# VectorE's scans, value split and spill positions ahead of the moments of tiles 5 to 24, and those tiles' G spread further into the front

## The chip, the cores and the metric

The kernel runs on one core of a Trainium2 chip. The metric is the device time of one execution in microseconds, as the median of several runs. Engines are called by what they do: TensorE multiplies matrices (PE in the rows, PEld its weight loads), VectorE is DVE, ScalarE is ACT, GpSimd is POOL, and SyncE (SP) issues transfers.

## The reference, cut to what matters

There are 3125 nodes of 256 numbers and 50000 edges. A layer norm of x feeds a graph branch and an attention branch, and their sum goes through a mixture of eight experts.

```
xn  = layernorm(x)
gnn = relu(segment_sum(edge_weight * xn[dst], src) @ W_gnn)
x   = x + gnn + linear_attention(xn)
out = x + mixture_of_experts(layernorm(x))
```

The change concerns only what stands ahead of the segment sum. The kernel multiplies first and gathers afterwards: it makes G = xn @ W_gnn for all nodes, stores it as a table in DRAM, and later sums rows of that table edge by edge.

## The kernel before

The nodes are 25 tiles of 125 (`NT`, `T`). The edges lie as 128 lanes by 391 columns (`J`), in 17 windows (`NW`) of 23 columns (`COLS`). The first fifth of the kernel, called the front here, does two things that do not depend on each other.

**The slots.** Each edge is given a slot in a grid of 450 blocks of 128 edges, so that a block belongs to one tile. VectorE makes a `mask` of each tile (25 comparisons), runs a scan along it (`seen`, 25 instructions), splits the edge's values into bf16 fields (`vals`), and, once TensorE has counted the edges of each window in the matmul that reads `seen`, works out where spilled edges go (`spilled`, `spill_at`, `spill_b`). Then comes a loop over the 17 windows. In each, TensorE makes prefix sums in two halves ("prefix"), VectorE reduces them to a rank (`rank_f`, `spot_f`, `key`), builds one-hot lanes (`hot_lane`, "hot") and `fields` (six instructions, "field"), and TensorE places the edges by 23 + 8 matmuls ("place"), which ScalarE copies to `places`. After the loop VectorE reads `places` into `slot_col`, `slot_row` and `slot_w`, and the semaphore `slots_set` lets GpSimd's gathers begin.

**G.** x is loaded in two transfers, tiles 0 to 4 (`LN_SPLIT` = 5) and tiles 5 to 24. `moments(a, b, i)` on VectorE waits for transfer i and makes mean and reciprocal deviation of tiles a to b - 1 (`x_ready`). Per tile, ScalarE normalizes x in place; TensorE transposes it ("xturn"); ScalarE copies that to `xn_all`; TensorE multiplies with `wg_s` ("gee"); ScalarE copies the result to `g_out`; SyncE stores it to `table`. When the last tile is stored, SyncE writes zeros over a table called `extra` (8 transfers, 3.2 MB).

The order of both on TensorE, ScalarE, VectorE and SyncE comes from one list, `front()`. Each step has a place on a common scale on which a window is 10 long: prefix at 10w and 10w + 2, hot and field at 10w + 4, place at 10w + 15, xturn of tile t at -30 + 4.5t, gee 3 later. The list is sorted by that number. Each engine works through its own steps in this order and waits on semaphores; nothing overtakes on an engine. VectorE takes no part in xturn and gee, and its whole program ahead of the loop is written out by hand, `moments(LN_SPLIT, NT, 1)` between mask and scan.

GpSimd waits for all stores of G and for `slots_set` before its first gather. SyncE waits for the zeros and for `slots_set` before it loads what the next stage needs. Hence everything after the front starts from `slots_set`.

Of the kernel before, what the change touches and what calls it, by code (L numbers as in the profile page):

```python
# [17 lines left out]
F32, F32R, I32, U32, BF16 = mybir.dt.float32, mybir.dt.float32r, mybir.dt.int32, mybir.dt.uint32, mybir.dt.bfloat16  # L18
ALU = mybir.AluOpType
# [3 lines left out]
P = 128  # L23
N, D = 3125, 256
T = 125
NT = N // T
E = 50000
J = -(-E // P)
FULL = E // P
LAST = E - P * FULL  # L30
NW = 17
COLS = J // NW
LATE = 12
SPILL = 8
LN_SPLIT = 5
# [64 lines left out]
def front():  # L100


    at = []
    for w in range(NW):
        at.append((10 * w, 1, "prefix", w, 0))
        at.append((10 * w + 2, 1, "prefix", w, 1))
        at.append((10 * w + 4, 2, "hot", w, 0))
        at.append((10 * w + 4, 3, "field", w, 0))
        at.append((10 * w + 15, 4, "place", w, 0))
    for t in range(NT):  # L110
        at.append((-30 + 4.5 * t, 5, "xturn", t, 0))
        at.append((-27 + 4.5 * t, 6, "gee", t, 0))
    return [(name, i, j) for _, _, name, i, j in sorted(at)]


# [100 lines left out]
def build(nc, x, src, dst, edge_weight, w_gnn, wq, bq, wk, bk, wv, bv, wo, bo, gamma, beta, Wr, br,  # L216
          W1, b1, W2, b2, out):
    ctx = ExitStack()
    with ctx:
        def sb(name, shape, dt=F32, where=ctx):  # L220
            return where.enter_context(nc.sbuf_tensor(name, shape, dt))
# [6 lines left out]
        extra = nc.dram_tensor("extra", (N, D), F32, kind="Internal").ap()  # L228
# [21 lines left out]
        bias_rows = sb("bias_rows", [P // 4 + NE, BIAS], F32R)  # L250
# [8 lines left out]
        early = ExitStack()  # L259
# [16 lines left out]
        dst_i = sb("dst_i", [P, J], I32, early)  # L276
        weight = sb("weight", [P, J], F32, early)
        key = sb("key", [P, NW, COLS + SPILL], BF16, early)
        over_w = sb("over_w", [P, J], F32, early)
        col_now = sb("col_now", [P, 1], I32, early)  # L280
        row_now = sb("row_now", [P, 1], F32, early)

        with ExitStack() as placing:
            wg_s = sb("wg_s", [P, KD, D], F32, placing)
            x_in = sb("x_in", [P, NT, D], F32, placing)
            stat1 = sb("stat1", [P, NT, 6], F32, placing)
            mv1 = sb("mv1", [P, NT, 2], F32, placing)
            rs1 = sb("rs1", [P, 4, NT], F32, placing)
            g_out = sb("g_out", [P, 2, D], F32, placing)
            bias_in = sb("bias_in", [P // 4 + NE, BIAS], F32, placing)  # L290
            zeros = sb("zeros", [P, 800], F32, placing)
            src_i = sb("src_i", [P, J], I32, placing)
            tile_i = sb("tile_i", [P, J], I32, placing)
            tile_f = sb("tile_f", [P, J], F32, placing)
            rest = sb("rest", [P, J], F32, placing)
            tile_b = sb("tile_b", [P, J], BF16, placing)
            vals = sb("vals", [P, FIELDS, J + 1], BF16, placing)
            ones_b = sb("ones_b", [P, P], BF16, placing)
            ident_b = sb("ident_b", [P, P], BF16, placing)
            big_b = sb("big_b", [P, P], BF16, placing)  # L300
            below = sb("below", [P, P], F32, placing)
            below_b = sb("below_b", [P, P], BF16, placing)
            first_not = sb("first_not", [P, J], BF16, placing)
            mask = sb("mask", [P, NT, J + 1], BF16, placing)
            seen = sb("seen", [P, NT, J], BF16, placing)
            spilled = sb("spilled", [P, NW, NT], F32, placing)
            spill_at = sb("spill_at", [P, NW, NT], F32, placing)
            spill_b = sb("spill_b", [P, NW, NT], BF16, placing)
            rank_f = sb("rank_f", [P, COLS], F32, placing)
            spot_f = sb("spot_f", [P, SPILL], F32, placing)  # L310
            lane_of = sb("lane_of", [P, P, COLS + SPILL], BF16, placing)
            hot_lane = sb("hot_lane", [P, 2, P, COLS + SPILL], BF16, placing)
            fields = sb("fields", [P, 2, FIELDS, (COLS + 1) // 2, NT, 2], BF16, placing)
            places = sb("places", [P, C, FIELDS, NT], BF16, placing)
            flag = sb("flag", [P, NW, COLS + SPILL], F32, placing)
            count = sb("count", [P, 3], F32, placing)
        with ExitStack() as between:
            over_acc = sb("over_acc", [P, NT, D], F32, between)
# [105 lines left out]
        small_in, g_in, bias_split = sem("small_in"), sem("g_in"), sem("bias_split")  # L424
# [134 lines left out]
        def _(sp):  # L559
# [11 lines left out]
            for name, i, half in front_plan:  # L571
                if name == "gee":
                    t = i
# [2 lines left out]
            sp.wait_ge(zeros_set, 1)  # L576
            for k in range(8):
                w = N * D // T // 8
                sp.dma_start(extra.rearrange("(p a) n -> p (a n)", p=T)[:, k * w:(k + 1) * w], zeros[0:T, 0:w]).then_inc(zeros_out, 16)

            sp.wait_ge(zeros_out, 16 * 8)
            for b in range(2):
# [13 lines left out]
            for name, p, q in plan:  # L596
                if name == "keep":
                    t = p
# [429 lines left out]
        def _(dve):  # L1028
# [24 lines left out]
            def moments(a, b, i):  # L1053
                dve.wait_ge(x_loaded[i], 16)
                for t in range(a, b):
                    m = dve.bn_stats(stat1[0:T, t, :], x_in[0:T, t, :])
                s(m)
                for t in range(a, b):
                    m = dve.bn_aggr(mv1[0:T, t, :], stat1[0:T, t, :])
                s(m)  # L1060
                s(dve.tensor_scalar(rs1[0:T, 0, a:b], mv1[0:T, a:b, 1], EPS, None, ALU.add))
                rsqrt(dve, s, rs1[0:T, 0, a:b], rs1[0:T, 1, a:b], rs1[0:T, 2, a:b])
                dve.scalar_tensor_tensor(rs1[0:T, 3, a:b], mv1[0:T, a:b, 0], -1.0, rs1[0:T, 1, a:b], ALU.mult, ALU.mult).then_inc(x_ready, 1)
# [14 lines left out]
            for t in range(NT):  # L1078
                m = dve.tensor_scalar(mask[:, t, 0:J], tile_b[:, :], float(t), None, ALU.is_equal)
            s(m)  # L1080
            moments(LN_SPLIT, NT, 1)
            with nc.allow_low_precision(reason="counts up to 23 are whole numbers that bf16 holds"):
                for t in range(NT):
                    m = dve.tensor_tensor_scan(seen[:, t, :], first_not[:, :], mask[:, t, 0:J], 0.0, ALU.mult, ALU.add)  # L1084
# [16 lines left out]
            for w in range(1, NW):  # L1101
                s(dve.tensor_tensor(spill_at[:, w, :], spill_at[:, w - 1, :], spilled[:, w - 1, :], ALU.add))
            dve.tensor_scalar(spill_b[:, :, :], spill_at[:, :, :], float(2 * P), None, ALU.min).then_inc(spill_set, 1)

            for name, i, half in front_plan:
                if name == "prefix":
                    w = i
                    n = LATE if half else COLS - LATE
                    lo = COLS - LATE if half else 0
                    dve.wait_ge(prefix_mm, 2 * w + half + 1)  # L1110
                    m = dve.tensor_reduce(rank_f[:, lo:lo + n], prefix_p(w, half).rearrange("p t j -> p j t"), AX.X, ALU.max)
                    if half:
                        m = dve.tensor_reduce(spot_f[:, :], spot_p.rearrange("p t j -> p j t"), AX.X, ALU.max)
                    s(m)
                    dve.sem_inc(half_ranked, 1)
                    if half:
                        last = key[:, w, COLS - SPILL:COLS]
                        s(dve.tensor_scalar(key[:, w, 0:COLS], rank_f[:, :], -(BIG + 1.0), None, ALU.add))
                        s(dve.scalar_tensor_tensor(spot_f[:, :], spot_f[:, :], -(BIG + P - 1.0), last, ALU.add, ALU.add))
                        s(dve.scalar_tensor_tensor(key[:, w, COLS:COLS + SPILL], last, float(P), spot_f[:, :], ALU.is_ge, ALU.mult))  # L1120
                if name == "hot":
                    w = i
                    n = COLS + SPILL
                    if w >= 2:
                        dve.wait_ge(placed, w - 1)
                    dve.tensor_tensor(hot_lane[:, w % 2, :, 0:n], lane_of[:, :, 0:n], key[:, w, 0:n].unsqueeze(1).to_broadcast([P, P, n]),  # L1126
                                      ALU.is_equal).then_inc(hot_set, 1)
                if name == "field":
                    w = i
                    lo, n = w * COLS, COLS  # L1130
                    if w >= 2:
                        dve.wait_ge(placed, w - 1)
                    n = COLS + 1
                    for f in range(FIELDS):
                        m = dve.tensor_tensor(fields[:, w % 2, f, :, :, :], mask[:, :, lo:lo + n].rearrange("p t (a u) -> p a t u", u=2),  # L1135
                                              vals[:, f, lo:lo + n].rearrange("p (a u) -> p a u", u=2).unsqueeze(2).to_broadcast([P, n // 2, NT, 2]),
                                              ALU.mult)
                    m.then_inc(field_set, 1)


            dve.wait_ge(bias_split, 1)
            dve.tensor_tensor(bias_rows[P // 4:, :], bias_in[P // 4:, :], bias_rows[P // 4:, :].bitcast(F32), ALU.subtract).then_inc(bias_split, 1)
            s(dve.tensor_scalar(flag[:, :, :], key[:, :, :], float(P), None, ALU.is_ge))
            spots = key[:, :, COLS:COLS + SPILL]
            dve.tensor_scalar(spilled[:, :, 0:SPILL], spots, 1.0, None, ALU.is_ge)
# [32 lines left out]
            for name, p, q in plan:  # L1178
# [194 lines left out]
                k = p  # L1373
# [34 lines left out]
```

## Time and profile before

| | us |
|---|---|
| median of 3 runs | 1140.59 (1136.2 to 1140.68) |
| the profiled execution, its own time | 1139.93 |
| its span, first to last instruction | 1138.0 |
| VectorE busy | 666.4 (59%) |
| TensorE busy | 857.4 (75%) |
| GpSimd busy | 621.7 (55%) |

In a timeline row the first number is the start from the beginning of the span, the second the time that the group of instructions took, and the bracket at the end says how long the engine was idle ahead of it and what released it. In the chain of work that ended last, each row is a piece of the path: start, length, who.

### The profile page before, as it was taken

How to read it: one execution, taken by the hardware profiler on the slowest of the kernel's cores; microseconds unless marked ns; L12 is line 12 of the kernel's file. 1: busy time of each engine (PE TensorE's matmuls, PEld its weight loads, DVE VectorE, ACT ScalarE, POOL GpSimd, SP SyncE). 2: the span in 40 equal slices, each digit the busy share in tenths (PEclk: the TensorE clock that was granted, in tenths of full speed). 3: DMA queues.
4: the chain of work that ended last, by engine and by line, in shares of the span. 5: the costliest groups of instructions: out<-in, count | busy, mean ns of one | idle time of the engine just before them, and what ended most of it. 6: DMA issues, size and time to landing. Idle time of an engine off the chain costs nothing.

```text
span 1138.0 us, 14896 instructions
## 1 busy us (share of the span) xinstructions
PE 857.4 (75%) x4316; PEld 658.0 (58%) x4316; DVE 666.4 (59%) x1845; ACT 235.5 (21%) x550; POOL 621.7 (55%) x571
## 2 busy tenths in 40 slices
PE   1227766449998577978887788887978887878995
PEld 1115555439997355856665556565756565656774
DVE  6598999946776586565536455464545455552221
ACT  1003310004543120012212111120201121212442
POOL 0000000047777666767777777777777777741332
PEclk9658987769999767579889879697978889878998
DMA  5201121056556733444445444444444454433232
GB/s 157 71 9 33 33 78 54 1 168 194 136 133 165 268 93 97 110 125 118 128 114 131 111 132 117 125 115 124 105 109 123 117 126 114 121 74 72 47 57 33
DMA packets 81313, 120.56 MB, mean 106 GB/s; under 512 B 16593, under 2 KB 62272, under 8 KB 81236
## 3 DMA queue, kind: packets, MB, share of 16 engines
q0 software_dynamic: 36064, 72.86, 26.6%
q1 hardware_dynamic: 40164, 40.53, 11.9%
q10 hardware_dynamic: 5008, 6.22, 1.8%
q8 instruction: 39, 0.64, 0.2%
q14 instruction: 38, 0.31, 0.1%
HBM read 90.96 MB, written 28.55 MB: 105 GB/s over the span
## 4 chain that ended last, share of the span: by engine, by line
PE 38%; DVE 19%; DMA 18%; issue 12%; POOL 10%; ACT 2%; ACTq 1%; SPq 1%; POOLq 1%; DVEq 0%
PE bank L899 11%; DMA rows<-table,slot_col 7%; POOL rows L690 7%; DMA out<-y,x_blk 5%; DVE fields L1135 4%; PE bank L912 4%; DMA x_in<-in_x 3%; POOL out L709 3%; DVE hot_lane L1126 2%; PE bank L909 2%; DVE seen L1084 2%; PE bank L1000 2%; DMA x<-base 2%; PE bank L1009 1%; PE bank L1021 1%
## 5 line engine op out<-in xcount | busy, mean ns | idle before, releaser
L690 POOL DMA_INDIRECT rows<-table,slot_col x450 | 463.0, 1029 | 386.5 <-DVEq L1173 236.1
L899 PE MATMUL bank<-rows,onehot 128*125 128x256 f32 x900 | 304.2, 447 | 89.1 <-DMA rows<-table,slot_col 88.7
L899 PEld LDWEIGHTS bank<-rows,onehot 128*125 128x125 f32 x900 | 172.4, 217 | 138.8 <-DMA rows<-table,slot_col 97.0
L709 POOL DMA_INDIRECT out<-y,x_blk x56 | 91.7, 1638 | 101.3 <-DMA out<-y,x_blk 55.4
L1383 DVE TENSOR_TENSOR h_l<-bank,h_h 128x512 fp32r<-128x512 f32 x56 | 38.7, 691 | 128.7 <-ACT h_h L816 128.6
L699 POOL DMA_INDIRECT routed<-z,to_row x50 | 64.5, 1290 | 23.0 <-issue 21.5
L1188 DVE TENSOR_TENSOR onehot<-lane_row,slot_row 128x750 f32<-128x750 f32 x75 | 70.3, 937 | 8.4 <-PE bank L899 5.3
L1021 PE MATMUL bank<-w2h,h_h 128*128 x224 | 72.4, 323 | 0.0
L1190 DVE TENSOR_TENSOR onehot<-onehot,slot_w 128x750 f32<-128x750 f32 x75 | 70.6, 941 | 2.6
L1135 DVE TENSOR_TENSOR fields<-mask,vals 128x600 bf16<-128x600 bf16 x102 | 70.8, 763 | 0.0
L856 PE MATMUL bank<-fields,hot_lane 128*128 128x150 bf16 x391 | 43.7, 286 | 33.4 <-issue 33.4
L1380 DVE TENSOR_TENSOR x_l<-bank,x_h 128x256 fp32r<-128x256 f32 x56 | 23.3, 417 | 75.3 <-ACT x_h L806 75.3
L1022 PE MATMUL bank<-w2l,h_h 128*128 x224 | 66.4, 296 | 0.0
L1023 PE MATMUL bank<-w2h,h_l 128*128 x224 | 66.3, 296 | 0.0
L856 PEld LDWEIGHTS bank<-fields,hot_lane 128*128 128x128 bf16 x391 | 40.8, 150 | 35.9 <-issue 35.6
L811 ACT ACTIVATE h<-bank 128x512 f32<-128x512 f32 x56 | 33.4, 597 | 131.2 <-PE bank L1002 131.2
L821 ACT ACTIVATE y<-bank,x_blk 128x256 f32<-128x256 f32 x56 | 26.5, 474 | 152.2 <-PE bank L1023 152.2
L1000 PE MATMUL bank<-w1h,x_h 128*128 x112 | 56.0, 500 | 0.0
L879 PE MATMUL bank<-wg_s,xn_all 128*125 128x256 f32 x100 | 35.1, 484 | 20.2 <-ACT xn_all L742 20.2
L1021 PEld LDWEIGHTS bank<-w2h,h_h 128*128 128x128 f32 x224 | 45.4, 202 | 7.6 <-issue 0.9
L1001 PE MATMUL bank<-w1l,x_h 128*128 x112 | 49.4, 441 | 0.0
L1002 PE MATMUL bank<-w1h,x_l 128*128 x112 | 49.3, 441 | 0.0
(243 smaller groups left out, 1512.9 us busy)
## 6 DMA issues: line engine op xcount, KB each, us to landing
x_blk<-routed SPq DMA_DIRECT2D x56, 129.0 KB, 2.8
rows<-table,slot_col POOLq DMA_INDIRECT x450, 3.0
w2l<-in_L_ffn_W SPq DMA_DIRECT2D x8, 512.0 KB, 10.7
w1l<-in_L_ffn_W ACTq DMA_DIRECT2D x8, 512.0 KB
table<-g_out SPq DMA_DIRECT2D x25, 125.0 KB
extra<-zeros SPq DMA_DIRECT2D x8, 390.6 KB
x_keep<-in_x SPq DMA_DIRECT2D x25, 125.0 KB
extra_in<-extra SPq DMA_DIRECT2D x25, 125.0 KB
```

What stands on the lines that cost most here:

```text
L690: pool.indirect_dma_start(rows[:, x_ % RING, :], None, table, bass.IndirectOffsetOnAxis(ap=slot_col[:, x_ // C, x_ % C:x_ % C + 1], axis=0))\
L699: pool.indirect_dma_start(routed, bass.IndirectOffsetOnAxis(ap=to_row[0:T, p % 2, b, k:k + 1], axis=0), z[0:T, p % 2, b, k, :], None).then ...
L709: pool.indirect_dma_start(out, bass.IndirectOffsetOnAxis(ap=x_blk[:, k % XBUF, D + 1:ROW].bitcast(I32), axis=0), y[:, k % YBUF, :], None, ...
L856: pe.matmul(place_p[w % 2].rearrange("p (f t) -> p f t", f=FIELDS), hot_lane[:, w % 2, :, j], fields[:, w % 2, :, j // 2, :, j % 2], start ...
L899: pe.matmul(agg[t % 2][0:T, :], onehot[:, (i * parts_of(0) + part) % 2, x_ % PER_PAIR % PART, :], rows[:, x_ % RING, :], start=c == 0, sto ...
L1000: pe.matmul(h_p, x_h[:, k % 2, c, :], high, start=False, stop=False)
L1021: pe.matmul(y_p, h_h[:, c, :], high, start=False, stop=False)
L1022: pe.matmul(y_p, h_h[:, c, :], low, start=False, stop=False)
L1023: m = pe.matmul(y_p, h_l[:, c, :], high, start=False, stop=c == HC - 1)
L1135: m = dve.tensor_tensor(fields[:, w % 2, f, :, :, :], mask[:, :, lo:lo + n].rearrange("p t (a u) -> p a t u", u=2), vals[:, f, lo:lo + n]. ...
L1188: s(dve.tensor_tensor(now, iota_row[:, :].unsqueeze(1).to_broadcast([P, hi - lo, T]), row_of.unsqueeze(2).to_broadcast([P, hi - lo, T]), A ...
L1190: dve.tensor_tensor(now, now, w_of.unsqueeze(2).to_broadcast([P, hi - lo, T]), ALU.mult).then_inc(onehot_set, 1)
```

## The change

It moves `moments(LN_SPLIT, NT, 1)` behind the scan, the value split and the spill positions. In `front()` it puts tiles 0 to 4 at -40 + 4t and tiles 5 to 24 at 8 + 6.4(t - 5), so that tile 24's gee stands at 132.6 where it stood at 81. One subtraction for `bias_rows` moves from behind VectorE's loop to the fields of window 5. The buffer `zeros` shrinks from 800 to 200 columns, and the transfers that write zeros read it four times over. `over_w` and `below` share other buffers, and `flag` becomes bf16.

```diff
     for t in range(NT):
-        at.append((-30 + 4.5 * t, 5, "xturn", t, 0))
-        at.append((-27 + 4.5 * t, 6, "gee", t, 0))
+        x_ = -40 + 4 * t if t < LN_SPLIT else 8 + 6.4 * (t - LN_SPLIT)
+        at.append((x_, 5, "xturn", t, 0))
+        at.append((x_ + 3, 6, "gee", t, 0))
...
-            zeros = sb("zeros", [P, 800], F32, placing)
+            zeros = sb("zeros", [P, 200], F32, placing)
...
-            flag = sb("flag", [P, NW, COLS + SPILL], F32, placing)
+            flag = sb("flag", [P, NW, COLS + SPILL], BF16, placing)
...
-                sp.dma_start(extra.rearrange("(p a) n -> p (a n)", p=T)[:, k * w:(k + 1) * w], zeros[0:T, 0:w]).then_inc(zeros_out, 16)
+                sp.dma_start(extra.rearrange("(p a) n -> p (a n)", p=T)[:, k * w:(k + 1) * w].rearrange("p (r n) -> p r n", r=4), zeros[0:T, :].unsqueeze(1).to_broadcast([T, 4, w // 4])).then_inc(zeros_out, 16)
...
             s(m)
-            moments(LN_SPLIT, NT, 1)
             with nc.allow_low_precision(reason="counts up to 23 are whole numbers that bf16 holds"):
...
             dve.tensor_scalar(spill_b[:, :, :], spill_at[:, :, :], float(2 * P), None, ALU.min).then_inc(spill_set, 1)
+            moments(LN_SPLIT, NT, 1)
...
+                if name == "field" and i == 5:
+                    dve.wait_ge(bias_split, 1)
+                    dve.tensor_tensor(bias_rows[P // 4:, :], bias_in[P // 4:, :], bias_rows[P // 4:, :].bitcast(F32), ALU.subtract).then_inc(bias_split, 1)
...
-            dve.wait_ge(bias_split, 1)
-            dve.tensor_tensor(bias_rows[P // 4:, :], bias_in[P // 4:, :], bias_rows[P // 4:, :].bitcast(F32), ALU.subtract).then_inc(bias_split, 1)
```

VectorE, from the masks to the first rank of the window loop, before. The eleven small instructions behind BN_AGGR are the reciprocal deviation, which ends in L1063.

```order
L1079 TENSOR_SCALAR mask<-tile_b 128x391 x25
L1056 BN_STATS stat<-x_in 125x6 x20
L1059 BN_AGGR mv<-stat 125x2 x20
...
L1063 SCALAR_TENSOR_TENSOR rs<-mv,rs 125x20
L1084 SCALAR_TENSOR_TENSOR seen<-first_not,mask 128x391 x25
L1088 SCALAR_TENSOR_TENSOR vals<-tile_f,src_f 128x391
...
L1103 TENSOR_SCALAR spill_b<-spill_at 128x425
L1111 TENSOR_REDUCE rank_f<-bank 128x11
```

The same stretch of VectorE's order with the change (line numbers are one higher in part of the file).

```order
L1080 TENSOR_SCALAR mask<-tile_b 128x391 x25
L1084 SCALAR_TENSOR_TENSOR seen<-first_not,mask 128x391 x25
L1088 SCALAR_TENSOR_TENSOR vals<-tile_f,src_f 128x391
...
L1103 TENSOR_SCALAR spill_b<-spill_at 128x425
L1057 BN_STATS stat<-x_in 125x6 x20
L1060 BN_AGGR mv<-stat 125x2 x20
...
L1064 SCALAR_TENSOR_TENSOR rs<-mv,rs 125x20
L1112 TENSOR_REDUCE rank_f<-bank 128x11
```

The moments have gone from ahead of the scan to directly ahead of the loop.

TensorE at the start of the loop, before. The matmul that reads `seen` for 425 columns is the count; those of 275 and 300 columns are the halves of a prefix; L869 is xturn and L879 gee. The rows run from the xturn of tile 6 to that of tile 8.

```order
L869 MATMUL bank<-ident,x_in 128x125 x2
L836 MATMUL bank<-seen,ones_b 128x425
L840 MATMUL bank<-seen,ones_b 128x275
L841 MATMUL bank<-mask,below_b 128x275
L879 MATMUL bank<-wg_s,xn_all 125x256 x2
L869 MATMUL bank<-ident,x_in 128x125 x2
L840 MATMUL bank<-seen,ones_b 128x300
L841 MATMUL bank<-mask,below_b 128x300
L845 MATMUL bank<-mask,big_b 128x200
L846 MATMUL bank<-spill_b,ident_b 128x200
L879 MATMUL bank<-wg_s,xn_all 125x256 x2
L869 MATMUL bank<-ident,x_in 128x125 x2
```

TensorE at the same place with the change, from the gee of tile 4 to that of tile 5.

```order
L880 MATMUL bank<-wg_s,xn_all 125x256 x2
L837 MATMUL bank<-seen,ones_b 128x425
L841 MATMUL bank<-seen,ones_b 128x275
L842 MATMUL bank<-mask,below_b 128x275
L841 MATMUL bank<-seen,ones_b 128x300
L842 MATMUL bank<-mask,below_b 128x300
L846 MATMUL bank<-mask,big_b 128x200
L847 MATMUL bank<-spill_b,ident_b 128x200
L870 MATMUL bank<-ident,x_in 128x125 x2
L841 MATMUL bank<-seen,ones_b 128x275
L842 MATMUL bank<-mask,below_b 128x275
L880 MATMUL bank<-wg_s,xn_all 125x256 x2
```

The count has only tiles 0 to 4 ahead of it, and window 0 has no tile inside it. From then on one gee and at times one xturn stand between a window's place and the next first half of a prefix, where two or three such steps stood.

SyncE around its zeros, before; `over_any` is read by the branch that follows.

```order
L562 DMA x_in<-in_x 125x20x256
L575 DMA table<-g_out 125x256 x25
L579 DMA extra<-zeros 125x800 x8
L484 TENSOR_LOAD over_any
L484 ISA x2
```

And with the change.

```order
L563 DMA x_in<-in_x 125x20x256
L576 DMA table<-g_out 125x256 x25
L580 DMA extra<-zeros 125x4x200 x8
L485 TENSOR_LOAD over_any
L485 ISA x2
```

The order is the same; each zeros transfer is cut into pieces of 200 numbers.

## Rows read from the trace of the kernel before

**Rows 1.** The page's chain that ended last, shares of the span.

```profile
PE 38%; DVE 19%; DMA 18%; issue 12%; POOL 10%; ACT 2%; ACTq 1%; SPq 1%; POOLq 1%; DVEq 0%
```

**Rows 2.** That chain in order of time, front: start, length, who.

```profile
7.27 34.77 DMA x_in<-in_x
...
42.13 6.64 DVE stat L1056 x20
...
239.35 1.15 POOL rows L690
```

**Rows 3.** Timeline of DVE, masks to spill positions.

```profile
23.32 4.37 DVE L1079 TENSOR_SCALAR mask<-tile_b 128x391 bf16<-128x391 bf16 x25
42.13 6.63 DVE L1056 BATCH_NORM_STATS2 stat<-x_in 125x6 f32<-125x256 f32 x20 [14.44 <-DMA x_in<-in_x]
...
52.93 21.67 DVE L1084 TENSOR_TENSOR_SCAN seen<-first_not,mask 128x391 bf16<-128x391 bf16 x25
...
78.30 0.60 DVE L1100 TENSOR_SCALAR spilled<-bank 128x425 f32<-128x425 f32 x1
...
82.47 0.39 DVE L1103 TENSOR_SCALAR spill_b<-spill_at 128x425 bf16<-128x425 f32 x1
```

**Rows 4.** Timeline of DVE, first reduce of windows 0, 6, 16; `bias_rows`.

```profile
82.77 0.43 DVE L1111 TENSOR_REDUCE rank_f<-bank 128x11 f32<-128x275 f32 x1
...
136.52 1.04 DVE L1111 TENSOR_REDUCE rank_f<-bank 128x11 f32<-128x275 f32 x2
...
220.52 1.05 DVE L1111 TENSOR_REDUCE rank_f<-bank 128x11 f32<-128x275 f32 x2
...
228.47 0.95 DVE L1142 TENSOR_TENSOR bias_rows<-bias_in,bias_rows 8x768 fp32r<-8x768 f32 x1
```

**Rows 5.** Waits of DVE in 83:232: who for whom, total, times, longest.

```profile
DVE rank_f L1111 <- PE bank L846: 2.9, 5, 1.3
```

**Rows 6.** Timeline of PE: the gee of tile 4, xturns, a place, a prefix.

```profile
46.80 1.57 PE L879 MATMUL bank<-wg_s,xn_all 128*125 128x256 f32 x4 [0.47 <-ACT xn_all L742]
...
53.70 0.68 PE L869 MATMUL bank<-ident,x_in 125*128 125x125 f32 x2 [5.32 <-ACT x_in L732]
...
57.87 0.68 PE L869 MATMUL bank<-ident,x_in 125*128 125x125 f32 x2 [0.96 <-ACT x_in L732]
...
92.75 2.06 PE L856 MATMUL bank<-fields,hot_lane 128*128 128x150 bf16 x23
94.64 0.82 PE L859 MATMUL bank<-fields,hot_lane 128*128 128x150 bf16 x8
...
99.80 0.44 PE L840 MATMUL bank<-seen,ones_b 128*128 128x275 bf16 x1
...
101.09 1.67 PE L879 MATMUL bank<-wg_s,xn_all 128*125 128x256 f32 x4
```

**Rows 7.** Busy time by stretch: PE, PEld, DVE, ACT, POOL; PE clock, DMA, GB/s.

```profile
53.00:82.80 29.80, 7.70 (x19) 3.78 (x19) 29.01 (x54) 3.48 (x8) 0.00 (x0) 0.50 0.03 9
...
90.90:153.40 62.50, 47.77 (x356) 36.99 (x355) 57.09 (x93) 21.84 (x55) 0.00 (x0) 0.96 0.11 33
161.50:228.50 67.00, 37.93 (x290) 34.04 (x290) 63.79 (x105) 2.37 (x8) 0.00 (x0) 0.70 0.10 41
```

**Rows 8.** Timeline of SyncE's queue (SPq): when the zeros were issued.

```profile
154.09 12.10 SPq L579 DMA_DIRECT2D extra<-zeros  x8
```

**Rows 9.** Stretches with zeros alone, then x_in alone, on DMA (columns as Rows 7).

```profile
164.00:168.00 4.00, 2.78 (x18) 1.99 (x16) 4.00 (x5) 0.29 (x1) 0.00 (x0) 0.60 0.32 129
...
32.00:36.00 4.00, 0.00 (x0) 0.00 (x0) 0.00 (x0) 0.00 (x0) 0.00 (x0) 0.76 0.34 111
```

**Rows 10.** Timeline behind the loop: PE's last place, then DVE.

```profile
231.38 1.05 PE L859 MATMUL bank<-fields,hot_lane 128*128 128x150 bf16 x8
...
231.46 0.16 DVE L1150 TENSOR_TENSOR over_n<-count 128x1 f32<-128x1 f32 x1
...
232.98 0.95 DVE L1159 SCALAR_TENSOR_TENSOR slot_col<-places 128x450 int32<-128x450 bf16 x1 [0.25 <-ACT places L756]
```

More of the change, by code:

```diff
@@ L278, in build @@
         key = sb("key", [P, NW, COLS + SPILL], BF16, early)
-        over_w = sb("over_w", [P, J], F32, early)
         col_now = sb("col_now", [P, 1], I32, early)
@@ L294, in build @@
             tile_f = sb("tile_f", [P, J], F32, placing)
+            over_w = tile_f
             rest = sb("rest", [P, J], F32, placing)
@@ L300, in build @@
             big_b = sb("big_b", [P, P], BF16, placing)
-            below = sb("below", [P, P], F32, placing)
+            below = rest[:, 0:P]
             below_b = sb("below_b", [P, P], BF16, placing)
@@ L1127, in _ @@
                                       ALU.is_equal).then_inc(hot_set, 1)
+                if name == "field" and i == 5:
+                    dve.wait_ge(bias_split, 1)
+                    dve.tensor_tensor(bias_rows[P // 4:, :], bias_in[P // 4:, :], bias_rows[P // 4:, :].bitcast(F32), ALU.subtract).then_inc(bias_split, 1)
                 if name == "field":
                     w = i
-                    lo, n = w * COLS, COLS
                     if w >= 2:
                         dve.wait_ge(placed, w - 1)
-                    n = COLS + 1
+                    lo, n = w * COLS, COLS + 1
                     for f in range(FIELDS):
```

## The prediction, made before the changed kernel was run

> **What bounds the kernel now.** I read the page first, then the chain of work that ended last, then the timelines of VectorE and TensorE in the front. No engine is busy all the time, and the chain is mixed: TensorE 38%, VectorE 19%, transfers 18% [rows 1]. So what a change in one stage is worth has to be read there. In the order of time the chain's front starts with 34.8 us of waiting for the second load of x, goes on with the moments of tiles 5 to 24, and ends at GpSimd's first gather at 239.35 us [rows 2]. Everything later is released by that point, so a microsecond taken from the front is a microsecond of the whole.
>
> The timeline of VectorE shows what the load costs. The masks end at 23.32 + 4.37 = 27.69 us. Then VectorE is idle for 14.44 us until x arrives at 42.13, although the scan that stands behind the moments needs only the masks [rows 3]. The reader is to see there a wait with independent work queued behind it.
>
> In the loop VectorE is nearly always busy. From the start of window 6 to that of window 16 it takes 84.00 us for ten windows, and window 16 takes 7.95 [rows 4]. All 17 at that pace would be 16 x 8.40 + 7.95 = 142.35 us. The loop took 228.47 - 82.77 = 145.70, so 3.35 us were lost, all ahead of window 6; most of it is shown as waits of the second reduce for TensorE's prefix, 2.9 us in five waits [rows 5]. In those windows TensorE also did 2.2 tiles of G per window (a tile each 4.5 of a scale on which a window is 10), and its order put up to three steps of G between a place and the next prefix.
>
> **The change, part by part.**
>
> *The moments behind the spill positions.* The stretch from the scan's start to the end of `spill_b` took 82.47 + 0.39 - 52.93 = 29.93 us [rows 3]. It now starts at 27.69 and ends at 57.62. The moments took 52.93 - 42.13 = 10.80 us from first to last [rows 3]; their x was there at 42.13, so they run from 57.62 to 68.42 without a wait. The loop began at 82.77 [rows 4] and now begins at 68.42: 14.35 us earlier, which is the old idle time. VectorE waits in between for the count. TensorE has only tiles 0 to 4 ahead of the count, and the gee of tile 4 ended at 46.80 + 1.57 = 48.37 [rows 6]; the scan ends at 49.4, and `spilled` stood 25.4 us behind the scan's start [rows 3], so at 53.1. There are about 4 us of cover; a G store that lands later than that would move the loop one to one.
>
> *What the moments hold up.* Tiles 5 and up are now normalized from 68.4 instead of 53 us. TensorE's xturn of tile 5 stands behind both prefix halves of window 0 and ahead of the first half of window 1, which VectorE wants some 8 us later. That xturn is short, 0.68 us [rows 6], and the ScalarE step ahead of it no longer. Cost nothing.
>
> *G spread to 1.56 tiles a window.* TensorE has to do in one window: a place, 94.64 + 0.82 - 92.75 = 2.7 us; two prefix halves with their spots, 101.09 - 99.80 = 1.3 us; and 1.56 tiles, each at most 57.87 - 53.70 = 4.17 us when the clock is half and every copy of ScalarE is waited for [rows 6]. That worst case is 10.5 us, above VectorE's 8.4. Before, with 2.22 tiles a window, the same sum is 13.3 us, and yet windows passed in about 9, because the ScalarE waits lie under places and prefixes and because the granted clock was 0.96 of full in 90.9 to 153.4 us [rows 7]. Taken by that row's busy time, TensorE was occupied 47.77 us in about seven windows, 6.8 a window at 2.22 tiles; at 1.56 it is near 6. So I expect VectorE to wait 0.5 us in all, with bounds of 0 and 3.35 (as before). Saving against before: 3.35 - 0.5 = 2.85 us.
>
> *Clock.* This is where a rule speaks against the change. While TensorE did G the granted clock was 0.96; with places and prefixes alone, 0.70; ahead of the loop, where it did little, 0.50 [rows 7], that is the lower of its levels, 1.2 GHz. The new density lies between the first two and lasts longer. The Trainium skill, page TensorE: Matmul & The Clock Gate, section "HAM oscillation — how this bites in real kernels", says that matmuls in bursts with waits between them drop to half clock and begin each burst cold. By the rows I take a clock of 0.75 to 0.95, by which the window is 7 to 8 us and hidden; by the rule followed to its end every window would run at half clock, which is the slower rival below.
>
> *`bias_rows`.* 0.95 us [rows 4] move from behind the loop into window 5. Behind it they were covered: `over_n` was ready at 231.62, while TensorE's last place ended at 232.43 and `slot_col` followed at 232.98, released by ScalarE's copy [rows 10]. In the loop VectorE has no cover, so I charge all 0.95 us. Cover could be an idle moment in window 5, and then it is 0.
>
> *`flag` in bf16, the zero memset, shared buffers.* The first lies under the same last place, the second ahead of x's first load. No matmul or VectorE instruction changes its shape otherwise. Nothing.
>
> *The zeros.* They follow the last G store. Tile 24's gee now stands at 132.6 of the scale, ahead of window 12's place at 135, which comes when window 13 begins: 68.42 + 6 x 16.8 + 7.95 + 0.95 = 178.1 us. So the zeros are issued at about 179 us instead of 154.09 [rows 8]. They moved at 129 GB/s in pieces of 3200 bytes; x came at 111 GB/s in pieces of 1024 bytes [rows 9]. 3.2 MB at the first rate are 25 us. Pieces of 800 bytes are bounded above by the time per piece of the second, 1024 B / 111 GB/s = 9.2 ns, times 4000 = 37 us. They land between 204 and 216. `slots_set` came about 1 us ahead of the first gather, 238, and comes at 222 now. Even the upper bound has 6 us of cover. Without cover the next loads of SyncE would be late by the excess, and the first gathers would share the transfers; a few us at most. Taken as zero.
>
> **Sum.** Loop end: 68.42 + 142.35 + 0.95 + 0.5 = 212.2 us against 228.47. That is 16.25 us earlier, and nothing behind it is changed. The profiled execution's own time is 1139.93 (span 1138.0), so it becomes 1123.7; the median of the runs shown is 0.66 above that execution, so I forecast 1124. That is 1.4% less.
>
> **The rivals.**
>
> *Less than that: TensorE stays late in the loop.* The waits for the prefix stay (3.35 us: 1126.6) or grow, now that G goes on to window 13. For it: 0.4 to 1.3 us in one wait before. Against it: fewer steps of G ahead of each prefix. With a further 5 us it gives 1127 to 1134.
>
> *Slower: TensorE's clock falls to half in the loop with G.* Then the window is 10.5 us, 2.1 above VectorE's, for 20 / 1.56 = 12.8 windows: 27 us. The loop ends at 68.42 + 143.3 + 27 = 238.7, 10.3 us later than before, and the kernel takes about 1151 us. It decides from a TensorE window of 8.4 + 16.7 / 12.8 = 9.7 us upwards. For it: the half clock at the start, and the rule named above. Against it: 0.96 in 90.9 to 153.4, and the waits of ScalarE that lie under other work.
>
> *No change: the wait only moves.* If the count is late, or the first stage behind the front waits for something with its own clock, the 14.35 us come back. That needs the G store of an early tile 14 us late, or zeros landing near 236 us. The rows leave no room for it; 1135 to 1146.
>
> *More: both gains and a denser start of the gathers*, below 1119.
>
> **How the numbers follow.** A measurement of this kernel can tell about 0.5% (5.7 us) from no change, so faster means below 1134.9. Chances: my forecast, 1119 to 1127, 0.70; less gain, 1127 to 1134.9, 0.19; no change 0.05; slower 0.03; more gain 0.03. Faster is 0.92. The range reaches from 1119.5 (the lowest run before was 4.4 us under the median, taken off the forecast) to 1130 (waits as before and 3 us for the zeros or the clock).
>
> **What would show it.** The scan starts at about 27.7 us and VectorE's idle of 14.44 us is gone; the moments stand at 57.6 with no wait; window 0's reduce is at 68.4; the second reduces wait under 1 us in all; `bias_rows` is in window 5; zeros are issued near 179 and over before 216; the first gather is near 223. I am wrong if TensorE's granted clock in 70 to 175 us is below 0.7 with long waits of `rank_f`, if `spilled` waits for the count, or if the rest of the kernel from the first gather on is more than 2 us longer than the 899 us that it took.

## The result, and the profile after

The changed kernel takes 1123.62 us (median of 4 runs, 1120.72 to 1126.15) against 1140.42 us before (4 runs). The ratio is 0.9864, with a 95% interval of 0.983 to 0.9898. The forecast was 1124. The profiled execution has a span of 1124.2 us where it was 1138.0.

The timeline of VectorE after, from the masks to the first reduce of the window loop (start, length, what, and in brackets the idle time ahead of it), answers to [rows 3] and the first of [rows 4]:

```profile
22.59 4.36 DVE L1080 TENSOR_SCALAR mask<-tile_b 128x391 bf16<-128x391 bf16 x25
26.99 21.68 DVE L1084 TENSOR_TENSOR_SCAN seen<-first_not,mask 128x391 bf16<-128x391 bf16 x25
...
52.38 0.60 DVE L1100 TENSOR_SCALAR spilled<-bank 128x425 f32<-128x425 f32 x1
...
56.54 0.39 DVE L1103 TENSOR_SCALAR spill_b<-spill_at 128x425 bf16<-128x425 f32 x1
56.84 6.63 DVE L1057 BATCH_NORM_STATS2 stat<-x_in 125x6 f32<-125x256 f32 x20
...
67.62 1.05 DVE L1112 TENSOR_REDUCE rank_f<-bank 128x11 f32<-128x275 f32 x2
```

The durations are those of before to a hundredth. What has gone is the bracket of 14.44 us: neither the scan nor `spilled` nor the moments carry one. The count, which `spilled` needs, was not late either: TensorE had ended the gee of tile 4 at 45.75 us and stood idle for 2.98 us until the scan was done at 48.7. The loop begins at 67.62 instead of 82.77 us.

VectorE's waits in the loop after (who for whom, total, times, longest), which answer to [rows 5]:

```profile
DVE rank_f L1112 <- PE bank L847: 0.4, 1, 0.4
DVE rank_f L1112 <- PE bank L842: 0.4, 1, 0.4
```

The page's chain of the changed kernel answers to [rows 1]: transfers fall from 18% to 16%.

```profile
PE 39%; DVE 20%; DMA 16%; issue 12%; POOL 10%; ACT 1%; ACTq 1%; POOLq 1%; DVEq 0%; SPq 0%
```

The bias step, VectorE's end of the loop, and SyncE's queue after [rows 4, 8 and 10]:

```profile
113.66 0.95 DVE L1131 TENSOR_TENSOR bias_rows<-bias_in,bias_rows 8x768 fp32r<-8x768 f32 x1
...
216.72 0.95 DVE L1160 SCALAR_TENSOR_TENSOR slot_col<-places 128x450 int32<-128x450 bf16 x1 [0.25 <-ACT places L757]
```

```profile
179.46 27.44 SPq L580 DMA_DIRECT2D extra<-zeros  x8
222.16 0.31 SPq L590 DMA_DIRECT2D x_keep<-in_x  x1
```

GpSimd's gathers, all 450 in one row, first and last start; before, then after:

```profile
L690 POOL DMA_INDIRECT rows<-table,slot_col x450: 942/953/1808, 239.4 to 993.0; - x150
```

```profile
L691 POOL DMA_INDIRECT rows<-table,slot_col x450: 945/957/1809, 223.1 to 979.0; - x150
```

The first gather is 16.3 us earlier, the last only 14.0. I take such a row from every kernel below, since the first start measures the front alone, free of what varies behind it. From first to last gather it took 753.6 us before and 755.9 after, and between 748.2 and 755.7 in all other kernels but one (e6). The changed kernel alone gave 755.9 and 750.0 us in its two profiles (e10). The stage behind the front thus varies by 5.9 us within one kernel and by 7.7 us over all, nearly half of the gain, which is why single profiles do not decide by their span.

### The profile page after: what moved, and what is told of

Its sections match the earlier page's. It is cut to its first block, busy times and chain, and to the rows that moved or that the text cites. A ratio compares the mean times of both kernels' runs of the same rounds, so it can differ in the third digit from the quotient of the medians.

```text
span 1124.2 us, 14895 instructions
## 1 busy us (share of the span) xinstructions
PE 860.7 (77%) x4316; PEld 660.3 (59%) x4316; DVE 667.8 (59%) x1845; ACT 235.9 (21%) x550; POOL 624.4 (56%) x571
## 4 chain that ended last, share of the span: by engine, by line
PE 39%; DVE 20%; DMA 16%; issue 12%; POOL 10%; ACT 1%; ACTq 1%; POOLq 1%; DVEq 0%; SPq 0%
PE bank L900 11%; POOL rows L691 7%; DMA rows<-table,slot_col 6%; DMA out<-y,x_blk 6%; DVE fields L1138 4%; PE bank L913 4%; POOL out L710 3%; DVE hot_lane L1127 2%; PE bank L910 2%; DVE seen L1084 2%; DMA x<-base 2%; PE bank L1001 2%; PE bank L1022 1%; PE bank L1010 1%; PE bank L857 1%
## 5 line engine op out<-in xcount | busy, mean ns | idle before, releaser
L913 PE MATMUL bank<-w_in,xn_all 128*125 128x256 f32 x200 | 47.8, 382 | 0.0
```

The source lines that it names most:

```text
L913: m = pe.matmul(o[0:T, :], xt[:, k, :], w[:, k, :], start=k == 0, stop=k == KD - 1)
```

## The experiments

All kernels start from the changed one unless said otherwise. Ratios are against the kernel before, measured again beside each group of kernels. e10, e11 and e12 are one profiled execution each.

**e1_dense_g and e11_dense_again: the same tiles 4.5 apart.**

```diff
-        x_ = -40 + 4 * t if t < LN_SPLIT else 8 + 6.4 * (t - LN_SPLIT)
+        x_ = -40 + 4 * t if t < LN_SPLIT else 8 + 4.5 * (t - LN_SPLIT)
```

> The changed kernel, but tiles 5 to 24 stand 4.5 apart on the scale again instead of 6.4, from 8 onwards. Theory (the gain is the idle 14.4 us of VectorE, filled; the wider spacing only takes away small waits in the window loop): the loop still begins at 67.6 us, the waits of the rank reduces for TensorE's prefix rise from 0.8 us to about 3, the first gather comes at 225 to 226 instead of 223.1, and the time is about 1126. Rival A (the spacing carries much of the gain): the loop ends 8 us or more later and the time is 1132 or above. Rival B (the spacing does nothing, as the first waits came only from G lying inside window 0 and 1): waits stay under 1 us and the first gather is at 223.

1126.49 us, ratio 0.987 (0.984 to 0.99). By this time alone e1 can't be told from the change (0.983 to 0.9898); what follows rests on the front of single profiles. The loop begins at 67.97, but the first gather comes at 230.5 us. The waits for the prefix are much larger than expected:

```profile
DVE rank_f L1112 <- PE bank L847: 5.3, 5, 1.6
DVE rank_f L1112 <- PE bank L842: 2.9, 3, 1.6
```

The stretches say where (PE, PEld, DVE, ACT, POOL busy; TensorE's granted clock; DMA share; GB/s). First e1, then the changed kernel in the same stretches:

```profile
68.00:100.00 32.00, 23.98 (x127) 17.32 (x128) 25.97 (x47) 8.94 (x21) 0.00 (x0) 0.68 0.07 21
100.00:130.00 30.00, 22.58 (x173) 17.37 (x171) 25.93 (x41) 9.25 (x23) 0.00 (x0) 0.94 0.11 31
```

```profile
68.00:100.00 32.00, 24.31 (x150) 18.44 (x150) 30.39 (x51) 8.60 (x21) 0.00 (x0) 0.77 0.07 19
100.00:130.00 30.00, 21.59 (x154) 17.05 (x154) 27.73 (x49) 7.15 (x18) 0.00 (x0) 0.84 0.08 25
```

In e1 TensorE's clock is 0.68 of full in the first 32 us of the loop, and VectorE is busy in 26 of them. Two of the waits, 3.1 us together, end at 95.79 and 97.81 us, and the clock was 0.51 from 92 to 98 us, near the lower of its levels (1.2 GHz). But the clock is not all of it. At 117.77 VectorE waited for 1.39 us, although the clock was 1.00 from 112 to 123 us. TensorE there:

```profile
115.46 0.31 PE L841 MATMUL bank<-seen,ones_b 128*128 128x275 bf16 x1
115.60 0.29 PE L842 MATMUL bank<-mask,below_b 128*128 128x275 bf16 x1
116.09 1.13 PE L880 MATMUL bank<-wg_s,xn_all 128*125 128x256 f32 x4 [0.20 <-ACT xn_all L743]
117.06 0.31 PE L841 MATMUL bank<-seen,ones_b 128*128 128x300 bf16 x1
```

A gee, which itself waits for ScalarE's copy, stands between the two halves of one prefix, and VectorE's second reduce waits behind it. That is a cost of the order at full clock. A second execution of the same kernel followed.

> The changed kernel with tiles 5 to 24 4.5 apart, once more, one profile. In the first one VectorE waited 8.2 us for the prefix where 3 had been expected, all while TensorE's granted clock was 0.68 in 68 to 100 us. Theory now (a tile density at which TensorE is the later of the two whenever its clock is half): waits between 3 and 9 us again, most of them in windows 2 to 5, and no fewer than with 6.4. Rival (the 8.2 us were an accident of one execution): waits under 2 us.

3.9 us of waits, first gather at 226.0. So the dense order loses 3 to 7 us of the front against the changed kernel. The execution that lost less had the higher clock in the first stretch, 0.80 against 0.68; one of its waits, 1.2 us at 113.27, again fell at a clock of 1.00. The rival (an accident) falls; my own figure of 3 us is near the second execution and was too low for the first.

**e12_step54: 5.4 apart.**

```diff
-        x_ = -40 + 4 * t if t < LN_SPLIT else 8 + 6.4 * (t - LN_SPLIT)
+        x_ = -40 + 4 * t if t < LN_SPLIT else 8 + 5.4 * (t - LN_SPLIT)
```

> The changed kernel with tiles 5 to 24 5.4 apart, between 4.5 and 6.4, one profile. Theory (TensorE's work per window of 8.4 us decides): waits for the prefix between those of 6.4 (0.8 us) and of 4.5 (8.2 us), 1 to 5 us, and a first gather between 223 and 228. Rival (only the first windows matter, whatever the spacing): waits as with 4.5.

Waits of 1.2 us, first gather at 223.1. The loss comes with the density: 8.2 and 3.9 us at 4.5, 1.2 at 5.4, and 0 to 0.8 us in the six profiles with tiles 6.4 apart and windows of 23 columns (the changed kernel, e3, e4, e5, e7 and e10). A low clock at the start of the loop does not explain it alone: from 68 to 84 us it was 0.56 in e1 and 0.60 in e11, but also 0.59 in e3 and 0.63 in e4, which have the wide spacing and waited for 0 and 0.6 us.

**e10_change_again: the changed kernel, unchanged.**

> The changed kernel once more, one profile, to see how far its front repeats. Theory (the front is nearly all VectorE's own work): first gather within 1.5 us of 223.1, waits for the prefix under 2 us; what varies by several us between executions is the gather stage behind it. Rival (TensorE's clock falls in the loop in some executions and not in others): waits of 3 us or more, first gather at 226 or later.

One wait of 0.3 us, first gather at 222.9, span 1116.7. The front repeats within 0.2 us. The 7.5 us between the two spans lie behind it, 5.9 of them between first and last gather (750.0 us against 755.9).

**e2_order_only: before, with the new places of xturn and gee alone.** The edit is the three lines of the list in the diff of the change.

> The kernel before with the new places of xturn and gee in the list alone; the moments stay ahead of the scan, zeros and the bias step stay as before. Theory: VectorE keeps its idle of 14.4 us ahead of the moments, the loop begins at about 82.5, the waits for the prefix fall from 3.3 us to under 1, the first gather comes at 236.5 to 237, and the time is about 1138. Rival (the spacing carries much of the gain): the first gather comes at 231 or earlier and the time is 1132 or less.

1135.49 us, ratio 0.9971 (0.9948 to 0.9994), first gather at 236.9 us: 2.5 earlier than before. VectorE's idle stays, and the loop's waits have nearly gone:

```profile
42.66 6.63 DVE L1057 BATCH_NORM_STATS2 stat<-x_in 125x6 f32<-125x256 f32 x20 [14.62 <-DMA x_in<-in_x]
...
83.28 0.44 DVE L1112 TENSOR_REDUCE rank_f<-bank 128x11 f32<-128x275 f32 x1
```

```profile
DVE rank_f L1112 <- PE bank L847: 0.3, 1, 0.3
```

The opposite part, the moments moved under the old list, can't be run: the old list puts tile 5's xturn ahead of the count on TensorE, and VectorE would wait for the count ahead of the moments that tile 5 waits for. It would stand still. This is read from the two orders. So the move needs some new order, and e1 is its nearest form.

**e3_bias_behind: the bias subtraction behind the loop again.**

```diff
-                if name == "field" and i == 5:
-                    dve.wait_ge(bias_split, 1)
-                    dve.tensor_tensor(bias_rows[P // 4:, :], ...).then_inc(bias_split, 1)
...
+            dve.wait_ge(bias_split, 1)
+            dve.tensor_tensor(bias_rows[P // 4:, :], ...).then_inc(bias_split, 1)
             s(dve.tensor_scalar(flag[:, :, :], key[:, :, :], float(P), None, ALU.is_ge))
```

> The changed kernel with the bias subtraction behind VectorE's loop again. Theory: its 0.95 us leave the loop; TensorE also idles 1 us less ahead of window 5's place, so that its clock may stay up and window 7 loses its two waits of 0.4 us. The first gather comes 0.95 to 1.7 us earlier than 223.1, near 222, and the time is about 1122, which the times alone can't tell from 1123.6. Rival (the step is hidden where it stands, or is on the path behind the loop too): the first gather stays at 223 within 0.3 us.

First gather at 221.7, 1.4 us earlier; 1123.97 us, ratio 0.9855 (0.9817 to 0.9893), which can't be told from the change. No wait of `rank_f` is left in this profile. In the changed kernel TensorE, short of work while VectorE does the bias step, idles ahead of the next place, and a gee behind that place is slow:

```profile
115.08 1.05 PE L880 MATMUL bank<-wg_s,xn_all 128*125 128x256 f32 x4
119.44 2.56 PE L857 MATMUL bank<-fields,hot_lane 128*128 128x150 bf16 x23 [3.31 <-issue]
...
125.02 2.07 PE L880 MATMUL bank<-wg_s,xn_all 128*125 128x256 f32 x4 [0.47 <-ACT xn_all L743]
...
126.88 0.44 PE L841 MATMUL bank<-seen,ones_b 128*128 128x275 bf16 x1
```

A gee takes 1.05 us ahead of the pause and 2.07 behind it; the two waits of 0.4 us follow at once. But the bias step does not decide this: in e10 it is in place too, the pause is 2.78 us and the gee behind it takes 1.13, as in e3, where the pause is 2.18. So only the 0.95 us are sure, and the rest is as the clock falls.

**e4_moments_mid: the moments directly behind the scans.**

```diff
             m.then_inc(seen_set, 1)
+            moments(LN_SPLIT, NT, 1)
...
-            moments(LN_SPLIT, NT, 1)
```

> The changed kernel with the moments of tiles 5 to 24 directly behind the scans, ahead of the value split and the spill positions. Theory (what counts is only that work which needs no x lies over the wait, and the scans alone, 21.7 us, are longer than the 14.4): the loop begins at the same 67.6 us within 0.3, the first gather at 223 within 0.5, the time is as with the change. Rival (the moments must come last, since x is late or the spill positions are what TensorE waits for): VectorE waits for x or TensorE's prefix is late, and the first gather is 1 us or more later.

1122.82 us, ratio 0.9856 (0.9828 to 0.9884), first gather at 222.4, loop from 67.29. Both places lie behind the arrival of x, and it makes no difference which of them the moments have.

**e5_zeros_wide: zeros of 800 columns, each transfer as before the change.** The two lines of `zeros` in the diff of the change are undone.

> The changed kernel with zeros of 800 columns again, so that each transfer moves pieces of 3200 bytes. Theory (the cut into 800-byte pieces slows the zeros from 129 to about 100 GB/s, but they end some 10 us ahead of slots_set, so it costs nothing): the issues of zeros take 12 to 13 us instead of 27.4, the rate is near 128 GB/s, and the first gather stays at 223 within 1 us. Rival (the slower zeros disturb the window loop or the first gathers): the first gather or the stage behind it is 2 us or more earlier than with the change.

1121.37 us, ratio 0.9841 (0.9807 to 0.9875); first gather at 221.7. Its loop began 0.6 us earlier than the changed kernel's and had none of its 0.8 us of waits for `rank_f`, which is all of the 1.4 us. SyncE issued the wide zeros in 14.9 us instead of 27.4, and from 192 to 204 us they moved at 127 to 132 GB/s. No gain from them is seen in the front, and the interval of the time holds the change's own ratio.

**e6_zeros_late: tiles 8.0 apart, so that the zeros land behind `slots_set`.**

```diff
-        x_ = -40 + 4 * t if t < LN_SPLIT else 8 + 6.4 * (t - LN_SPLIT)
+        x_ = -40 + 4 * t if t < LN_SPLIT else 8 + 8.0 * (t - LN_SPLIT)
```

> The changed kernel with tiles 5 to 24 another step further apart, 8.0 instead of 6.4: tile 24's gee then stands at 163 of the scale and the zeros, which wait for it, are issued near 204 us instead of 179 and land near 236, behind slots_set at 222. Theory (the zeros are hidden only as long as they land ahead of slots_set; then SyncE's first loads are late by the excess of 14 us, but the next stage wants them later): the first gather stays at 222 to 223, x_keep is issued at about 236, the stores of q begin 10 us late, and the time rises by 2 to 6 us against the change, to 1126 to 1130. Rival A (the excess is paid in full): 1137. Rival B (nothing waits for these loads): 1123 to 1124.

1143.17 us, ratio 1.0028 (1.001 to 1.0047): slower than the kernel before. The first gather was on time, at 222.3. The chain of this kernel that ended last, in order of time (start, length, who):

```profile
225.20 17.24 DMA extra<-zeros
242.45 0.47 SPq L485
243.45 0.31 SPq L590
...
257.79 2.25 SPq L596
260.09 1.42 SPq L612
261.55 6.21 DMA q_dram<-q_out
267.81 0.43 DVE k_map L1225
```

and VectorE behind it, waiting for a store of q:

```profile
267.48 0.42 DVE L1223 SCALAR_TENSOR_TENSOR q_out<-q_exp,q_pos 128x250 f32<-128x250 f32 x1 [22.04 <-DMA q_dram<-q_out]
```

The zeros, issued at 202.20, landed at 242.4, 40 us later, where those of the changed kernel took about 36 (below); from 222 on the gathers moved data too. SyncE could issue nothing until then, then came 16 us of loads, most of them experts' weights, as in the changed kernel, and only then the first store of q, at 260.09 instead of 239.50 us. The third q has no buffer until that store has landed; VectorE stood for 22 us, TensorE with it (no matmul from 250 to 260 us), and through `block_added` GpSimd's gathers too (770.3 us from first to last). In the changed kernel the third q waited for 0.41 us, and for ScalarE (in e10 for 0.65 us, and for the store).

Rival A, the excess paid in full, had the mechanism; its 1137 was too low as it took the excess for 14 us. By the two ratios the cost is 0.0164 of 1139.5, about 19 us, for 20 us of lateness.

**e7_src_first: the same idea on VectorE's first wait**, with the bias step behind the loop. The source indices get a semaphore of their own, `src_in`.

```diff
-            moments(0, LN_SPLIT, 0)
-            dve.wait_ge(edges_in, 16 * 6)
+            dve.wait_ge(src_in, 16 * 2)
...
                 m = dve.tensor_scalar(mask[:, t, 0:J], tile_b[:, :], float(t), None, ALU.is_equal)
             s(m)
+            moments(0, LN_SPLIT, 0)
+            dve.wait_ge(edges_in, 16 * 4)
```

> The same idea on the other wait of VectorE: the source indices get a semaphore of their own, and the tile number, the masks and then the moments of tiles 0 to 4 are done in that order, so that 8.2 us of index work lie over the wait for x's first transfer; the bias step stands behind the loop. Theory: the masks end near 18.5 us, the scan begins near 23 instead of 27, tiles 0 to 4 are normalized about 3.5 us later and still ahead of the count, and the first gather comes 4 to 4.5 us earlier than with the bias step behind alone (221.7), near 217.5; the time is about 1118. Rival (the G stores of tiles 0 to 4 are behind the second load of x anyway and now come later, so that the count is late on TensorE): VectorE waits at spilled and the first gather is at 220 or later.

1122.87 us, ratio 0.9838 (0.9806 to 0.9869); first gather at 222.6, no better than e3's 221.7. Neither theory nor rival: the count was not late. The indices came no earlier than x did:

```profile
15.22 0.36 DVE L1070 CAST src_f<-src_i 128x391 f32<-128x391 int32 x1 [8.88 <-DMA src_i<-in_src]
```

In the changed kernel the moments of tiles 0 to 4 began at 14.07 us. VectorE now waited for the indices instead of x, started 1.2 us later, and had the same work ahead of it: the loop began at 68.76 us, against 67.84 in e3.

**e8_pitch24: 24 columns a window.** `mask`, `seen` and `vals` get shape (..., 17, 24) for rows of 391 or 392, so that a window begins at an even bf16 column; the rest follows from that.

```diff
-            mask = sb("mask", [P, NT, J + 1], BF16, placing)
-            seen = sb("seen", [P, NT, J], BF16, placing)
+            mask = sb("mask", [P, NT, NW, COLS + 1], BF16, placing)
+            seen = sb("seen", [P, NT, NW, COLS + 1], BF16, placing)
...
-                        m = dve.tensor_tensor(fields[:, w % 2, f, :, :, :], mask[:, :, lo:lo + n].rearrange(...),
+                        m = dve.tensor_tensor(fields[:, w % 2, f, :, :, :], mask[:, :, w, 0:n].rearrange(...),
```

> The changed kernel with mask, seen and vals laid out with 24 columns a window instead of 23, so that every window begins at an even column. In the kernels so far a window of even number takes VectorE 7.9 us and an odd one 8.9, its fields instructions 3.6 and 4.7 us. Theory (the start at an odd column makes the difference): all 17 windows take 7.9 us, 8 us less in all; against it the scans are 4% longer (0.9 us) and the masks, written in rows of 23, may lose speed (4.4 us now, 4.4 to 11 then). The first gather comes 0 to 7 us earlier than 223.1, best guess 5. Rival (odd windows are slow for the sake of the buffer they write): the difference stays, and the first gather is 1 us or more later.

1115.63 us, ratio 0.9778 (0.975 to 0.9806); first gather at 216.9, 6.2 us earlier. The `fields` of windows 0 and 1 in the changed kernel, and then in e8:

```profile
71.95 3.65 DVE L1138 TENSOR_TENSOR fields<-mask,vals 128x600 bf16<-128x600 bf16 x6
...
79.81 4.78 DVE L1138 TENSOR_TENSOR fields<-mask,vals 128x600 bf16<-128x600 bf16 x6
```

```profile
76.13 3.57 DVE L1142 TENSOR_TENSOR fields<-mask,vals 128x600 bf16<-128x600 bf16 x6
...
83.92 3.60 DVE L1142 TENSOR_TENSOR fields<-mask,vals 128x600 bf16<-128x600 bf16 x6
```

The masks rose from 4.36 to 6.69 us and the scans from 21.68 to 22.58, and with slower copies into `vals` the loop began at 71.81 us, 4.2 later. It then took 134.0 us instead of 144.4: the rival, the buffer written, falls, as the buffers alternate as before and the difference between windows is gone. The Trainium skill, page VectorE: DVE Perf Modes, section "Mode 2×_1P — pack two bf16 into one 32-bit read", wants 16-bit operands that start at a multiple of 4 bytes for its two results a cycle; an odd bf16 column does not. The trace agrees in direction only: with a start at an odd column six instructions take 4.7 us instead of 3.6, a ratio of 1.3 and not of 2. Which mode VectorE used no run shows.

**e9_together: 24 columns, bias step behind the loop, zeros of 800 columns.**

> The changed kernel with 24 columns a window, the bias subtraction behind the loop, and zeros of 800 columns. Theory (all three act on VectorE's path ahead of slots_set or on nothing, and add up): first gather at 216.9, as with 24 columns alone, less the 1.4 us that the bias step behind the loop gave, near 215.5; the time 1113 to 1116, 0.976 to 0.980 of before. Rival (with shorter windows TensorE's prefix is late, so that it eats the gain): waits of rank_f above 2 us and a first gather at 217 or later.

1114.6 us, ratio 0.9778 (0.9752 to 0.9804), first gather at 215.8, no wait of `rank_f`. It is 2.2% faster than the kernel before and, by the two ratios, 0.9% faster than the change. It can't be told from e8.

## Why the prediction was right, and which step of it was not

**The idle of 14.4 us is filled.** Forecast: loop from 68.42 instead of 82.77; measured 67.62. 14.4 of the 15.15 us are the old idle; the other 0.7 lie ahead of it, as the first load of x was awaited until 14.07 us here and until 14.81 in the profile before. e2 keeps the idle and with it 13.8 of the 16.3 us; e4 shows that the order of the work that fills it does not matter.

**Waits in the loop.** I said 0.5 us within 0 to 3.35; 0.8 and 0.3 were seen. The loop took 212.02 - 67.62 = 144.4 us against the 143.8 of my sum. The sum for the loop's end was 212.2, and 212.02 came: luck in part, since the loop began 0.8 us earlier than forecast and took 0.6 longer. That the order matters was in the prediction, but as 2.85 us only. e1 and e11 show what I did not weigh: behind the filled idle the old density cost 8.2 and 3.9 us of waits, where the kernel before had 3.5. In that kernel tiles 5 and 6 and the xturn of tile 7 were done before the loop began at 82.77, while VectorE did scan and spill positions; with the moments last, no tile from 5 on can be. That this is why the waits grew is an argument and not shown. Of the change's gain in the front, 2.9 to 7.4 us hang on the wider spacing once the moments are moved, against 2.5 us for the spacing alone (e2).

**The clock, and the slower rival.** TensorE's granted clock was 0.85 in 68 to 178 us, in the middle of my 0.75 to 0.95. The slower rival, a half clock in every window, did not come true. It did in single ones: after an idle of 3.31 us the clock of 119 to 128 us was 0.58, and VectorE waited 0.76 us right then. In that window the trace agrees with the rule that the prediction took from the Trainium skill, page TensorE: Matmul & The Clock Gate, section "HAM oscillation — how this bites in real kernels"; in most others it does not. The rival's mechanism is real, then. Together with the dense order it cost 3 to 7 us in e1 and e11, never the 27 that I priced at half clock in all windows.

**The bias step.** Charged at 0.95; e3 gave 1.4, and 1.2 against the second profile of the change.

**The zeros, where they are covered.** Issued at 179.46 (I said 179). In the pieces of 800 bytes they moved at about 100 GB/s once under way, where 86 to 129 had been the bounds:

```profile
190.00:200.00 10.00, 7.20 (x56) 6.28 (x54) 9.60 (x15) 0.59 (x2) 0.00 (x0) 0.72 0.36 101
...
212.00:222.00 10.00, 4.16 (x33) 3.89 (x33) 5.97 (x20) 0.48 (x2) 0.00 (x0) 0.67 0.09 25
```

The second row has 0.25 MB of them left at 212 us. They landed near 215, about 7 us ahead of `slots_set` and close to the late bound of 216: the cover was nearer to its end than the forecast of no cost suggests.

**The zeros, where they are not.** This step failed. I wrote that without cover the next loads would be late by the excess, and put it at a few us at most. e6 shows about 19 us for 20 us of lateness. The sum did not need the step, as the cover held. I had looked at what SyncE loads next and not at what is queued behind those loads: the store of q, whose buffer VectorE needs, three tiles on.

**One check that I named was too tight.** I would have been wrong if the rest of the kernel were more than 2 us longer than 899; it was 1124.2 - 223.1 = 901.1. The second profile of the same kernel gave 893.8. The rest of this one kernel varies by 7.3 us on its own, and no criterion of 2 us can stand on one profile of it. For the same reason a forecast of 1124 against a measured 1123.62 is closer than the method can promise; what it got right is the front, 16.3 us where 16.25 had been forecast.

## What to carry to other kernels

Look for a wait that has work queued behind it on its engine which does not need what is waited for; if that work is long enough, the length of the wait is the gain, and a profile gives it to the microsecond. Then look at what the other engine does between the steps that are waited for, and thin it out, or part of the gain comes back as many small waits. And for a transfer that now ends near a gate, follow its queue to the last thing that stands in it: here the price of losing the cover was set by that, not by the next load.

## What the runs showed of the hardware beside that

Stores from 125 partitions moved 129 GB/s in pieces of 3200 bytes and 100 GB/s in pieces of 800, and SyncE needed 27.4 us instead of 12.1 (14.9 in e5) to issue eight of the latter. A bf16 `fields` instruction over 600 elements took about 600 ns from an even column and about 790 from an odd one, as a sixth of its group's time. The masks took 175 ns each over 391 elements in one row and 268 ns in rows of 23.
